# Expert stage in pairs of tiles, widths split 128 + 64, bias on VectorE, padding rows stored by SyncE

**Profile.** One profiled execution on the slowest core, in us unless ns is written; L12 is line 12 of the kernel. 1 busy time (PEld: TensorE's weight loads), 2 busy tenths in 40 slices (PEclk: granted clock), 3 DMA queues, 4 the chain that ended last, 5 costly groups with the idle time before them and its releaser, 6 DMA issues.

```text
span 2253.8 us, 62677 instructions
## 1 busy us (share of the span) xinstructions
PE 2152.9 (96%) x21772; PEld 1516.3 (67%) x21772; DVE 1691.4 (75%) x5811; ACT 1391.5 (62%) x2394; POOL 1009.1 (45%) x1448
## 2 busy tenths in 40 slices
PE   5899999999999999999999999999981999999997
PEld 5566666666666666666666666666641788888886
DVE  4688888888888888888888888888863666666664
ACT  0677777777777777777777777777770222222221
POOL 1024434344344444344343443444435466666665
PEclk9899999999999999999999999999995899999999
DMA  3222222222222222222322222222201676676664
GB/s 118 74 60 74 75 88 71 68 75 80 84 70 71 76 76 85 69 72 75 88 73 68 74 81 82 71 69 77 78 18 42 209 220 212 212 220 210 215 213 133
DMA packets 165605, 232.40 MB, mean 103 GB/s; under 512 B 70368, under 2 KB 115357, under 8 KB 165360
## 3 DMA queue, kind: packets, MB, share of 16 engines
q1 hardware_dynamic: 130992, 173.11, 26.4%
q0 software_dynamic: 34368, 55.99, 7.5%
HBM read 171.65 MB, written 56.91 MB: 101 GB/s over the span
## 4 chain that ended last, share of the span: by engine, by line
PE 72%; issue 12%; POOL 12%; DVE 1%; ACT 1%; DMA 0%; POOLq 0%; SPq 0%; DVEq 0%
PE job_bank L978 18%; PE pv_bank L1046 17%; PE pair_ps L1028 12%; POOL out L570 9%; PE job_bank L1070 7%; PE job_bank L1003 6%; PE pv_bank L1040 3%; PE pair_ps L1020 3%; PE job_bank L1054 2%; PE job_bank L1063 2%; POOL gate L568 1%; PE job_bank L991 1%; POOL sorted_rows L551 1%; PE pair_ps L954 0%; ACT probs L602 0%
## 5 line engine op out<-in xcount | busy, mean ns | idle before, releaser
L602 ACT ACTIVATE probs<-pair_ps 128x546 f32<-128x546 f32 x1536 | 878.3, 625 | 313.5 <-PE pair_ps L1028 298.5
L551 POOL DMA_INDIRECT sorted_rows<-rows,place x384 | 404.9, 1054 | 125.7 <-issue 125.7
L978 PE MATMUL job_bank<-w_patch_sb,x_sb 128*128 128x196 f32 x2304 | 430.4, 337 | 9.9 <-DVE h L696 6.2
L1046 PE MATMUL pv_bank<-probs,w_sb 128*32 128x273 f32 x6144 | 432.7, 399 | 0.2 <-ACT probs L602 0.2
L978 PEld LDWEIGHTS job_bank<-w_patch_sb,x_sb 128*128 128x128 f32 x2304 | 381.6, 192 | 24.3 <-issue 18.0
L623 ACT ACTIVATE hidden<-pair_ps,w_sb 96x256 f32<-96x256 f32 x280 | 116.4, 465 | 426.3 <-PE pair_ps L1130 426.3
L1028 PE MATMUL pair_ps<-qb_T,qa_T 32*128 32x273 f16 x3072 | 326.1, 282 | 6.6 <-ACT probs L602 5.4
L570 POOL DMA_INDIRECT out<-o_sb,in_sb x280 | 278.9, 996 | 112.3 <-issue 112.3
L1028 PEld LDWEIGHTS pair_ps<-qb_T,qa_T 32*128 32x128 f16 x3072 | 106.0, 92 | 247.8 <-ACT probs L602 105.7
L1046 PEld LDWEIGHTS pv_bank<-probs,w_sb 128*32 128x32 f32 x6144 | 174.3, 110 | 143.2 <-issue 15.8
L1130 PE MATMUL pair_ps<-turned,w_sb 96*96 96x256 f32 x1120 | 267.2, 381 | 0.0
(11 more groups left out here) (153 smaller groups left out, 3196.8 us busy)
## 6 DMA issues: line engine op xcount, KB each, us to landing
x_sb<-pieces SPq DMA_DIRECT2D x192, 384.0 KB, 3.4
w_sb<-experts SPq DMA_DIRECT2D x140, 336.9 KB, 3.4
in_sb<-sorted_rows SPq DMA_DIRECT2D x140, 200.0 KB, 2.6
txt_T_sb<-txt_T SPq DMA_DIRECT2D x64, 115.5 KB, 2.1
h<-txt SPq DMA_DIRECT2D x128, 48.0 KB
v_rest<-w_sb SPq DMA_DIRECT2D x384, 2.1 KB
sorted_rows<-rows,place POOLq DMA_INDIRECT x384
out<-o_sb,in_sb POOLq DMA_INDIRECT x280, 3.0
```

What stands on the lines that cost most here:

```text
L551: pool.indirect_dma_start(sorted_rows, bass.IndirectOffsetOnAxis(place[0:n, s, t:t + 1], 0), rows[0:n, s, t, :], None).then_inc(scattered[ ...
L602: act.activation(out_, src, ACT.Exp, scale=DK ** -0.5).then_inc(exp_done, 1)
L978: ins = pe.matmul(bank[:, at:at + E4], x_sb[:, q % X_SLOTS, k], w_patch_sb[:, k, :], start=k == 0, stop=k == KP - 1)
L1046: ins = pe.matmul(pv_bank[32 * c:32 * c + 32, 0:T], values[:, at:at + 32], probs[:, half, c, t, :], start=False, stop=j == NG - 1 and t == 1)
```

**Timings so far.**

| what | value |
|---|---|
| median of three executions | 2257.13 us |
| the profiled execution | 2255.59 us |
| span of its trace | 2253.8 us |
| PE busy | 2152.9 us (96%) |
| DVE busy | 1691.4 us (75%) |
| ACT busy | 1391.5 us (62%) |
| POOL busy | 1009.1 us (45%) |
| DMA | 232.40 MB, mean 103 GB/s |

**Reference program.**

```python
h = h + attention(layernorm(h))                       # (128, 273, 192)
x = layernorm(h)
logits = x @ router_w + router_b                      # 4 experts
idx = argmax(softmax(logits))
g = gelu(x @ w1[idx] + b1[idx])                       # 192 -> 192, exact gelu
y = g @ w2[idx] + b2[idx]                             # 192 -> 192
out = h + (y + x)
```

**Modification.** The expert stage works on pairs of tiles, 70 of them, with the same lags in pairs. The width is split into 128 and 64 rather than 96 and 96. The 64-wide piece of the first tile uses the upper rows of TensorE's array, that of the second tile the lower rows, so that their products stand side by side; the weights come in two transfers per tile. ScalarE copies the 128-wide transposed part out of PSUM, VectorE the 64-wide one. The second bias is no longer a row of the product: VectorE adds it from a table of all experts, with the expert's number loaded into a register. SyncE stores the padding rows by direct transfers, and fetches the first pair's weights before the rows are ready. Lines that are only removed are left out below.

```diff
-TILES = (B * T + NE * (TB - 1)) // TB
+TILES = 2 * -(-((B * T + NE * (TB - 1)) // TB) // 2)
...
+PAIRS = TILES // 2
+P_SLOTS = SLOTS_B // 2
+MAIN = (slice(0, 128), slice(64, D))
+PART = (slice(128, D), slice(0, 64))
+WC = 2 * D + 1
...
+PAIR_LAG = {"fetch": 0, "norm": 0, "turn": 1, "ffn1": 2, "rest": 2, "ffn2": 3}
+def run_pairs(eng, order, do):
     def turn(base, reg, first, end):
         for k in range(first, end):
             for name in order:
...
+                pair = Pair(base, reg, k - PAIR_LAG[name])
+                if pair.past(0) and (reg is not None or P_SLOTS * base + pair.pos < PAIRS):
+                    do[name](pair)
+    turn(0, None, 0, P_SLOTS)
+    turn(1, None, 0, P_SLOTS)
+    turns = PAIRS // P_SLOTS
     with eng.Fori(0, turns - 2) as j:
...
+        turn(2, j, 0, P_SLOTS)
+    turn(turns, None, 0, PAIRS % P_SLOTS + 3)
...
         in_sb = sb("in_sb", [128, SLOTS_B, TJ, ROW])
-        w_sb = sb("w_sb", [128, SLOTS_B, WC])
-        x2_sb = sb("x2_sb", [128, 2, TJ, D])
-        turned = sb("turned", [96, 2, 2, TB])
-        hidden = sb("hidden", [97, 2, 2, TB])
+        w_sb = sb("w_sb", [128, SLOTS_B + P_SLOTS, WC])
+        b_out_sb = sb("b_out_sb", [128, NE, D])
+        x2_sb = sb("x2_sb", [128, 2, TJ, 2 * D])
+        turned = sb("turned", [128, 2, TB])
+        turned_rest = sb("turned_rest", [128, TB])
+        hidden = sb("hidden", [128, 2, 2, TB])
+        hidden_rest = sb("hidden_rest", [128, 2, TB])
         o_sb = sb("o_sb", [128, SLOTS_B, TJ, D])
...
+            sp.wait_ge(consts_made, N_MADE)
+            sp.dma_start(sorted_rows[NE * CAP:NE * CAP + TB, :].rearrange("(p j) r -> p j r", j=TJ),
+                         pad_rows[:, None, :].to_broadcast([128, TJ, ROW])).then_inc(pads_stored, 16)
+            sp.wait_ge(pads_ready, 1)
+            for e in range(NE):
+                end = sp.value_load(region_end[0:1, e:e + 1], min_val=e * CAP, max_val=e * CAP + B * T)
+                sp.dma_start(sorted_rows[bass.ds(end, TB), :].rearrange("(p j) r -> p j r", j=TJ),
+                             pad_rows[:, None, :].to_broadcast([128, TJ, ROW])).then_inc(pads_stored, 16)
+            def at_tile(pair, x):
+                col = pair.tile(x)
+                return (sp.value_load(tile_at[0:1, 0, bass.ds(col, 1)], min_val=0, max_val=NE * CAP),
+                        sp.value_load(tile_at[0:1, 1, bass.ds(col, 1)], min_val=0, max_val=NE - 1))
+            def fetch_weights(slot, x, expert):
+                whole = experts[bass.ds(expert, 1)].rearrange("e p c -> (e p) c")
+                sp.dma_start(w_sb[:, 2 * slot + x], whole[MAIN[x], :]).then_inc(weights_in[slot], 16)
+                sp.dma_start(w_sb[64 * x:64 * x + 64, SLOTS_B + slot], whole[PART[x], :]).then_inc(weights_in[slot], 16)
+            def fetch(pair):
+                slot = pair.slot
+                first = pair.reg is None and pair.base == 0 and pair.pos == 0
+                if first:
+                    sp.wait_ge(tiles_ready, 1)
+                    for x in range(2):
+                        fetch_weights(slot, x, at_tile(pair, x)[1])
+                    sp.wait_ge(pads_stored, 16 * (NE + 1))
+                    for s in range(SLOTS):
+                        sp.wait_ge(scattered[s], 16 * NT * (B // SLOTS))
+                if pair.past(P_SLOTS):
+                    sp.wait_ge(rows_out[slot], pair.in_slot(16 * 2 * TJ))
+                for x in range(2):
+                    row, expert = at_tile(pair, x)
+                    sp.dma_start(in_sb[:, 2 * slot + x], sorted_rows[bass.ds(row, TB), :].rearrange(
+                        "(p j) r -> p j r", j=TJ)).then_inc(rows_in[slot], 16)
+                    if not first:
+                        fetch_weights(slot, x, expert)
+            run_pairs(sp, ["fetch"], {"fetch": fetch})
+            for k in range(P_SLOTS):
+                sp.wait_ge(rows_out[k], 16 * 2 * TJ * ((PAIRS - k + P_SLOTS - 1) // P_SLOTS))
...
+            def give_back(pair):
+                pool.wait_ge(out_ready, pair.tile(2))
+                pool.tensor_tensor(gate[:, pair.slot:pair.slot + 1], zero[0:1, :], zero[0:1, :], ALU.add).then_inc(gated, 1)
+                for k in (2 * pair.slot, 2 * pair.slot + 1):
+                    for j in range(TJ):
+                        pool.indirect_dma_start(out, bass.IndirectOffsetOnAxis(
+                            in_sb[:, k, j, TOK_AT:TOK_AT + 1].bitcast(i32), 0), o_sb[:, k, j, :], None,
+                            bounds_check=B * T - 1, oob_is_err=False).then_inc(rows_out[pair.slot], 16)
+            run_pairs(pool, ["ffn2"], {"ffn2": give_back})
...
+            def gelu(pair):
+                act.wait_ge(ffn1_done, pair.index(1))
+                for x in range(2):
+                    act.activation(hidden[:, pair.half, x, :], pair_ps[1][:, x, 0:TB], ACT.Gelu,
+                                   bias=w_sb[:, 2 * pair.slot + x, 2 * D:2 * D + 1])
+            def gelu_rest(pair):
+                for x in range(2):
+                    at = slice(64 * x, 64 * x + 64)
+                    ins = act.activation(hidden_rest[at, pair.half, :], pair_ps[1][at, x, TB:2 * TB], ACT.Gelu,
+                                         bias=w_sb[at, SLOTS_B + pair.slot, 2 * D:2 * D + 1])
                 ins.then_inc(gelu_done, 1)
...
+            def read_main(pair):
+                act.wait_ge(main_turned, pair.index(1))
+                if pair.past(1):
+                    act.wait_ge(ffn1_done, pair.index())
+                act.copy(turned[:].rearrange("p x t -> p (x t)"), pair_ps[0][:, 0, :]).then_inc(main_read, 1)
+            run_pairs(act, ["ffn1", "turn", "rest"], {"ffn1": gelu, "turn": read_main, "rest": gelu_rest})
...
+            dve.wait_ge(tiles_ready, 1)
+            def normed_rows(pair):
+                slot, half = pair.slot, pair.half
+                dve.wait_ge(rows_in[slot], pair.in_slot(32, 32))
+                if pair.past(2):
+                    dve.wait_ge(turn_done, pair.index(-1))
+                for x in range(2):
+                    for j in range(TJ):
+                        k = 2 * slot + x
+                        ins = dve.tensor_scalar(x2_sb[:, half, j, D * x:D * x + D], in_sb[:, k, j, 0:D],
+                                                in_sb[:, k, j, MEAN_AT:MEAN_AT + 1],
+                                                in_sb[:, k, j, RSTD_AT:RSTD_AT + 1], ALU.subtract, ALU.mult)
                 ins.then_inc(x2_ready, 1)
...
+                if pair.past(P_SLOTS):
+                    dve.wait_ge(rows_out[slot], pair.in_slot(16 * 2 * TJ))
+                dve.wait_ge(x2_ready, pair.index(1))
+                for x in range(2):
+                    k = 2 * slot + x
+                    ins = dve.tensor_tensor(o_sb[:, k], x2_sb[:, half, :, D * x:D * x + D], in_sb[:, k, :, 0:D], ALU.add)
+                ins.then_inc(summed, 1)
+                dve.wait_ge(summed, pair.index(1))
+                for x in range(2):
+                    k = 2 * slot + x
+                    expert = dve.value_load(tile_at[0:1, 1, bass.ds(pair.tile(x), 1)], min_val=0, max_val=NE - 1)
+                    ins = dve.tensor_tensor(o_sb[:, k], o_sb[:, k],
+                                            b_out_sb[:, bass.ds(expert, 1), :].to_broadcast([128, TJ, D]), ALU.add)
+                ins.then_inc(biased, 1)
+            def read_rest(pair):
+                dve.wait_ge(turn_done, pair.index(1))
+                if pair.past(1):
+                    dve.wait_ge(ffn1_done, pair.index())
+                dve.tensor_copy(turned_rest[:], pair_ps[0][:, 1, 0:TB]).then_inc(rest_read, 1)
+            def add_residual(pair):
+                dve.wait_ge(ffn2_done, pair.index(1))
+                dve.wait_ge(biased, pair.index(1))
+                if pair.past(P_SLOTS):
+                    dve.wait_ge(gated, pair.index(1 - P_SLOTS))
+                for x in range(2):
+                    k = 2 * pair.slot + x
+                    src = job_banks[x][:].rearrange("p (j c) -> p j c", j=TJ)[:, :, 0:D]
+                    dve.tensor_tensor(o_sb[:, k], src, o_sb[:, k], ALU.add).then_inc(out_ready, 1)
+            run_pairs(dve, ["turn", "norm", "ffn2"], {"norm": normed_rows, "turn": read_rest, "ffn2": add_residual})
...
+            def turn(pair):
+                pe.wait_ge(x2_ready, pair.index(1))
+                for x in range(2):
                     for j in range(TJ):
...
+                        at = 2 * 128 * x + 128 * j
+                        ins = pe.transpose(pair_ps[0][:, 0, at:at + 128],
+                                           x2_sb[:, pair.half, j, 256 * x:256 * x + 128], ident[:])
+                ins.then_inc(main_turned, 1)
+                for j in range(TJ):
+                    ins = pe.transpose(pair_ps[0][:, 1, 128 * j:128 * j + 128], x2_sb[:, pair.half, j, 128:256], ident[:])
                 ins.then_inc(turn_done, 1)
...
+            def ffn1(pair):
+                slot = pair.slot
```

(151 more changed lines are left out.)

**After the run.** Slower: a run takes 36.7% more time than it did.

The kernel after takes 3086.79 us (median of four executions, 3080.15 to 3088.62), the kernel before 2256.95 us. The ratio is 1.3671, with a 95% interval of 1.3647 to 1.3694. The prediction was 3010 us, 2880 to 3130.

A forecast was written before the change was run, and what follows sets the result against it. It took the round trip inside each step to bound the expert stage: 18.6 us per pair, 1228 us over 66 pairs, plus about 50 filling and draining, less about 10 padding stores; 760 more, written as 3010 us, 2880 to 3130.

The forecast's parts named there:

- TensorE sets the pace: Expert stage before: TensorE passes 133 tiles in 460 us, 3.46 us each; the change drops two of eight transposes per pair.
- The round trip: Expert stage, one residual add to the next inside one step: 18.6 us per pair instead of 6.9, paid by 66 pairs.
- the rest on VectorE: Expert stage, after the normalisations: six adds at 0.56 us take 3.4 us of each step.
- up to 1.1: VectorE's register loads may add up to 1.1 us per pair; quieter queues may take off as much.
- The prediction's own sum: Expert stage goes from about 508 us to 1268, 760 us more.
- Filling and draining: Start and end of the expert stage, outside the 66 paying pairs: adds about 50 us.
- The padding stores: SyncE's direct stores of padding rows in the expert stage: save about 10 us.
- strongest way to the other side: Rows run far enough ahead; GpSimd's four give-backs, 5.6 us per pair, set the pace: about 2165 us; faster 0.06.

**Why the prediction was right.**

The main cause: the change halved the number of units in the ring of slots (eight tiles became four pairs) and kept the lag of three units between a unit's normalisation and its residual add, so that the fetch of a pair waits for the output of the pair four before it, which VectorE finishes only one step earlier. Each step then holds the whole way from one residual add to the next, 19.6 us per pair against 6.9 before. It is shown from both sides: with six pair slots instead of four the kernel took 2263.66 us instead of 3086.79, and the kernel before, with four tile slots instead of eight and nothing else changed, went from 2256.7 to 3347.5 us.

Point by point:

- The prediction said that TensorE sets the pace before and that the change takes work from it. Both hold: with the ring opened (six slots, and the residual add ahead of the normalisation) TensorE is busy 5.7 us per pair (321.10 us for 56 pairs), against 6.9 before. But the gain was worth nothing in the kernel after, where TensorE waits 532 us (of the 1280 between 1770 and 3050) for normalised rows.
- The round trip was put at 18.6 us and measured 19.6 (66 steps from 1756.24 to 3049.40 us). Its terms in one step, predicted and measured: the end of the residual to the end of the fourth give-back (a GpSimd transfer of rows back to their tokens) 5.7 and 5.7; to the next fetch 2.7 and 2.8; to the second tile's fetch 2.7 (of which 0.5, for a third transfer, was in none of the rows named) and 3.0; to the first normalisation 2.6 and 2.4; normalisations 1.5 and 1.25; the rest on VectorE 3.4 and 4.25. The mis-sized term is the last one: the prediction left the two register loads out of the sum as "up to 1.1", and VectorE stands still for 0.86 and 0.28 us at them, 0.85 more per step than the adds alone. The errors of the other terms nearly cancel. The prediction's own sum, 760 us more than 2257, gives 3017 us, and not the 3010 that it wrote. The time came out 70 us above the sum, and 66 times 0.85 us are 56 of them.
- With the bias left out the kernel took 2934.83 us, 152 less. The bias was moved off TensorE, which no longer set the pace, onto the one path that did.
- Filling and draining were put at 50 us and took 54 (1731.25 to 1756.24 and 3049.40 to 3078.4). The padding stores were to save 10: the first row fetch comes 14.3 us earlier, 4 of which come from the part before, which ended that much sooner in this trace, so 10 are left, as forecast.
- As its strongest way to the other side the prediction named rows that run far enough ahead, with GpSimd's pace of 5.6 us per pair and 2165 us. With the ring opened the kernel took 2203.62 us. SyncE was left out of that pace: for two register loads and three transfers it took 3.1 us per tile, 6.2 per pair, without a wait in 350 us, more than GpSimd's 5.9 (329 of 350 us for 56 pairs). That SyncE sets the pace there is argued from these numbers; no run makes SyncE faster.
- The lower clock came with the waiting. The mean granted clock fell to 0.67, between the levels of 1.2 and 2.4 GHz, while TensorE waited some 8 us in each step for normalised rows; with the ring opened it was 1.00 with the same products, and in the kernel before with four tile slots, which has none of them, it was 0.66 between 1800 and 2150 us.

The Trainium skill, page "Perfetto Trace Analysis", section "Optimization Strategy", says that the same gap repeating on an engine that should be saturated can mean that buffers are too few for the next tile. The trace agrees: TensorE, busy through all of 460 us in the kernel before, waited 8.1 us per pair for normalised rows in the kernel after (532.0 us in 66 waits), and with two more pair slots only its weight load waited for them, 0.4 us in 400. The page "TensorEngine Tiling (Array Packing)" of the Trainium skill, section "Theoretical Speedup", gives up to 2 times for widths up to 64. In the timeline of the kernel after, two 64-wide products side by side (K 128, 256 columns) took 0.65 us and the two 128-wide ones behind them 1.13 us, so 1.7 times as many products in the same time; no run has the 64-wide ones one behind the other.

**What to carry to other kernels.**

In a ring of slots, count units: slots less the steps between the first use and the last is the room that hides the round trip from output to next input, and a step takes at least the round trip divided by that room. Here the step was 19.6 us with one unit of room, 11.2 with two (the residual add moved) and 7.05 with three (six pair slots), so round trips of 19.6, 22.4 and 21.2 us. When units are made larger in the same memory, the room shrinks twice, in number and because each lag now spans more work; write down the order of the engine that has both the first and the last use, and see whether its first use of unit k + slots waits for something that it does itself just before. Moving the late use ahead of the early one in that engine's order buys one step of room for no memory, here 560 us.

**What was not expected of the hardware.**

VectorE's bias add takes its place in the table from a register that is loaded from SBUF just before. The first such add of a pair started 0.86 us behind the sums that it must wait for, the second 0.28 us behind the first. With the loads and the bias adds left out the residual add, which then waits for the same sums, followed them without a gap (2018.21 and 1.03, then 2019.15), so the wait alone does not explain the 0.86 us. SyncE, with two such loads and three transfers to issue per tile, is an engine that can run full: with six pair slots and the residual add ahead it showed no wait in 350 us at 3.1 us per tile, while its issues alone (0.34, 0.33 and 0.49 us) are 1.2 of them. Another 1.5 us lie between the last issue of one tile and the first of the next, where the two loads stand.
